# Attention with scores in runs of three head pairs, and one or two steps of context between the runs

### Which function is being tuned?

```python
qkv = einsum('bsd,de->bse', x, Wqkv);  q, k, v = split(qkv, 3)
q, k = layernorm_scale_only(q), layernorm_scale_only(k)      # then 16 heads of 32
scores = einsum('bshd,bthd->bhst', q / sqrt(32), k)
attn = softmax(where(causal, -inf, scores))
ctx = einsum('bhst,bthd->bshd', attn, v)
x = layernorm(x + ctx.reshape(B, S, 512) @ out_W)
h = silu(x @ Wg.T) * (x @ Wu.T);  x = layernorm(x + h @ Wd.T)
```

### Which lines change?

Scores are now issued by pair and not by step, in runs of three pairs (one and a half steps). Behind each run stands context: after runs with an even number that of two steps, after those with an odd number that of one. So a group has 96 runs instead of 144. Matmuls, exponentials, adds, masks and buffers are the same, as is the order on every other engine.

```diff
-            def scores(g, t):
+            def scores(g, u):
+
+                t, p = divmod(u, 2)
                 ch, kb = steps[t]
-                if t in first:
+                if p == 0 and t in first:
                     mine = q_chunks[q_buffer[ch]]
                     pe.wait_ge(q_in[q_buffer[ch]], 64 * len(mine) * g + 64 * (mine.index(ch) + 1))
-                if kb == ST * ch:
+                if p == 0 and kb == ST * ch:
                     pe.wait_ge(ones_ready, 1 + ch + 1)
                     pe.wait_ge(k_in[ch], 48 * g + 48)
-                for p in range(2):
-                    u = 2 * t + p
-
-                    pe.wait_ge(exped, 2 * NS * g + u + 1)
-                    for i in range(2):
...
+                u = 2 * t + p
+
+                pe.wait_ge(exped, 2 * NS * g + u + 1)
+                for i in range(2):
+                    h = 2 * p + i
+                    ins = pe.matmul(score[u % RING][:, i, cut(t):], kstk[0:ROWS, h, kb * P:(kb + 1) * P],
+                                    qstk[0:ROWS, q_buffer[ch], h, cut(t):], start=True, stop=True)
+                ins.then_inc(scored, 1)
...
+            def score_phase(g, k, after):
+
+                for u in range(RING * k, RING * k + RING):
+                    if u < 2 * NS:
+                        scores(g, u)
+                    elif after:
+                        scores(g + 1, u - 2 * NS)
+
+            def weigh_phase(g, k):
+
+                for t in ((3 * k // 2 - 2, 3 * k // 2 - 1) if k % 2 == 0 else (3 * (k // 2),)):
+                    weigh(g, t)
+                    if t - 2 in last:
+                        sum_total(g, last.index(t - 2))
+
             def group(g, after):
 
-                for t in range(NS):
-                    if t + LAG < NS:
-                        scores(g, t + LAG)
-                    elif after:
-                        scores(g + 1, t + LAG - NS)
-                    weigh(g, t)
-                    if t + LAG - T_LAG in last:
-                        sum_total(g, last.index(t + LAG - T_LAG))
+                for k in range(1, 2 * NS // RING + 1):
+                    score_phase(g, k, after)
+                    weigh_phase(g, k)
                 sum_total(g, NCH - 1)
 
-            for t in range(LAG):
-                scores(0, t)
+            score_phase(0, 0, False)
```

More of the change, by code:

```diff
@@ L515, in attend @@
     NA = len(adds)
-    assert NS % PB == 0 and 2 * NS % RING == 0
+    assert NS % PB == 0 and 2 * NS % RING == 0 and NS % 3 == 0
     NM = sum(diagonal(t) for t in range(NS))
```

### Where does the old version spend its time?

How to read it: one execution, slowest core, us unless ns; L and a number is a source line. 1 busy time by engine, 2 the same in 40 slices (tenths; PEclk the granted TensorE clock), 3 DMA queues, 4 the chain that set the end, 5 groups by cost and what they waited for, 6 DMA issues and landing times. The chain is left out here.

```text
span 2496.4 us, 38175 instructions
## 1 busy us (share of the span) xinstructions
PE 2370.9 (95%) x12610; PEld 1409.3 (56%) x12610; DVE 1846.2 (74%) x1765; ACT 1291.2 (52%) x1583; POOL 610.2 (24%) x410
## 2 busy tenths in 40 slices
PE   8999967999999999899999999969999999999997
PEld 6777732333333333333333333337888888888885
DVE  6555655999979999799997999973565565555654
ACT  3333335788888888778887788831111111111111
POOL 1111113633346333364331653300000000000000
PEclk9999968999999999999999999989999999999998
DMA  4444376110552105522036220054121110211100
GB/s 171 154 155 155 143 200 138 59 48 22 122 123 65 48 22 109 123 69 57 23 85 134 69 69 22 14 171 149 35 68 34 35 51 19 66 35 34 35 17 17
DMA packets 126432, 197.70 MB, mean 79 GB/s; under 512 B 14992, under 2 KB 39568, under 8 KB 126224
## 3 DMA queue, kind: packets, MB, share of 16 engines
q1 hardware_dynamic: 126224, 195.10, 27.7%
HBM read 122.70 MB, written 72.35 MB: 78 GB/s over the span
## 5 line engine op out<-in xcount | busy, mean ns | idle before, releaser
L905 ACT ACTIVATE probs<-score 128x1024 f32<-128x1024 f32 (+3 forms) x1152 | 1024.8, 956 | 253.2 <-PE score L822 229.6
L972 DVE TENSOR_TENSOR total<-total,probs 128x2048 f32<-128x2048 f32 (+3 forms) x464 | 1069.7, 2305 | 45.2 <-POOL probs L780 22.5
L822 PE MATMUL score<-qstk,kstk 98*128 98x512 f32 (+3 forms) x2304 | 664.1, 410 | 51.5 <-DMA kstk<-k_hi 19.0
L822 PEld LDWEIGHTS score<-qstk,kstk 98*128 98x128 f32 x2304 | 382.5, 191 | 547.2 <-ACT probs L905 436.5
L838 PE MATMUL ctx_acc<-probs,values 128*32 128x512 f32 (+3 forms) x4608 | 582.6, 578 | 19.5 <-POOL probs L780 19.5
L1309 ACT ACTIVATE hidden<-slot,gate_scale_sb 128x512 f32<-128x512 f32 x128 | 88.3, 690 | 625.0 <-PE slot L1238 625.0
L780 POOL TENSOR_SCALAR_AFFINE_SELECT probs<-probs 128x512 f32<-128x512 f32 x128 | 193.6, 1513 | 735.8 <-ACT probs L905 735.8
L1394 DVE SCALAR_TENSOR_TENSOR hidden<-slot,up_scale_sb,hidden 128x512 f32<-128x512 f32 x128 | 96.1, 750 | 261.8 <-ACT hidden L1309 261.8
L1180 POOL TENSOR_TENSOR rstd<-veps,minus_half 128x1 f32<-128x1 f32 x64 | 36.7, 574 | 803.9 <-DVE veps L1358 803.9
L838 PEld LDWEIGHTS ctx_acc<-probs,values 128*32 128x32 f32 x4608 | 91.7, 108 | 214.9 <-issue 179.5
L1238 PE MATMUL slot<-xt_hi,wg_sb 128*128 128x512 f32 x512 | 201.5, 394 | 5.2 <-issue 5.2
(11 more groups left out here) (102 smaller groups left out, 2198.9 us busy)
## 6 DMA issues: line engine op xcount, KB each, us to landing
qstk<-q_hi SPq DMA_DIRECT2D x64, 256.0 KB
kstk<-k_hi SPq DMA_DIRECT2D x64, 256.0 KB, 12.6
wq_int<-in_wq SPq DMA_DIRECT2D x48, 256.0 KB, 2.8
wq_float<-wq_f SPq DMA_DIRECT2D x48, 256.0 KB, 2.1
x_raw<-in_x_t SPq DMA_DIRECT2D x32, 256.0 KB, 3.5
v_rows<-v_out SPq DMA_DIRECT2D x32, 256.0 KB, 2.0
q_hi<-part_hi SPq DMA_DIRECT2D x32, 256.0 KB, 2.0
q_lo<-part_lo SPq DMA_DIRECT2D x32, 256.0 KB, 2.3
```

The costliest lines, as they stand in the source:

```text
L822: ins = pe.matmul(score[u % RING][:, i, cut(t):], kstk[0:ROWS, h, kb * P:(kb + 1) * P], qstk[0:ROWS, q_buffer[ch], h, cut(t):], start=True ...
L905: act.activation(probs[:, t % PB, 2 * p:2 * p + 2, cut(t):], score[u % RING][:, :, cut(t):], ACT.Exp).then_inc(exped, 1)
L972: dve.tensor_tensor(into, into, now, ALU.add).then_inc(added, 1)
```

### What were the times without the change?

| | us |
|---|---|
| time, median of 3 | 2505.08 (2499.78 to 2505.93) |
| span of the profiled execution | 2496.4 |
| TensorE busy in the span | 2370.9 (95%) |
| VectorE busy | 1846.2 (74%) |
| ScalarE busy | 1291.2 (52%) |
| GpSimd busy | 610.2 (24%) |
| exponential of a pair, mean of 1152 | 0.956 |
| VectorE's add to the total, mean of 464 | 2.305 |
| mask of a diagonal step, mean of 128 | 1.513 |

### Faster or slower?

New time over old: 0.9966, so close to no change.

| | before | changed |
|---|---|---|
| time, median of 11 runs each | 2505.08 us | 2495.92 us |
| ratio, 95% interval | | 0.9966 (0.9957 to 0.9976) |
| span of the profiled execution | 2496.4 us | 2491.5 us |

The change makes the kernel 9 us faster, 0.34%. Forecast were 22 us (2483 us, range 2458 to 2512): the time lies in the range and the sign is right, but less than half of the gain came.

The account below looks back on a forecast made before the run. In attention TensorE was taken to set the pace, with ScalarE and VectorE close behind. The terms 25 + 10 + 18 - 15 - 16 gave 22 us faster, 2483 us, range 2458 to 2512.

Parts of the forecast that it names:

- The price of a round trip: In attention, one TensorE change from scores to context and back was estimated at 0.4 us; 192 fewer give 77 us.
- Plain steps: In attention, three plain steps take 6.17 us instead of 6.36, limited by ScalarE; about 400 plain steps give 25 us.
- Steps with sums on TensorE: In attention, the 48 steps with sums on TensorE, where ScalarE has slack, give 10 us more.
- Diagonal steps: In attention, 128 diagonal steps give up to 18 us.
- 15 us lost to masks: Context follows its exponential sooner while a mask takes 1.51 us, so the 16.2 us wait for masks grows by about 15.
- VectorE was to take back 16 us: In attention, VectorE is busy 19.76 of 20 us; faster steps fill the six probability buffers, taking back 16 us.
- The strongest way to slower: Runs of three leave no score buffer free, ScalarE idles, TensorE waits; 0.3 us lost per run, 2543 us; slower 0.13.

### Why the direction was right and the gain less than half

The kernel went from 2505.08 to 2495.92 us, 9 us faster, where 22 were forecast. The main cause of the gain is what the prediction named: TensorE changes between scores and context 192 times less, and a change there and back costs time. Three steps that hold one such change less went from 7.24 to 6.89 us where TensorE alone sets the pace, and from 6.36 to 6.02 us on plain steps when half of each exponential was left out. So a change there and back is worth 0.34 us, some 65 us in all. The kernel shows 9, since the other engines stand close behind TensorE: in the two traces 16.8 us of the 65 came back between the seventh and the 142nd step of the four head groups, and the three ends of groups took 11.0 us more. The steps of the prediction that failed are the diagonal steps and the ends of groups, for which its sum had no term. For the counts below, these steps were taken three by three, in 180 triples; the order of work repeats every three steps.

- **The price of a round trip was estimated at 0.4 us; it is 0.34.** Nearly right. The Trainium skill, in TensorEngine Tiling (Array Packing), Key Properties, says that changing the tiling mode drains TensorE. The trace agrees in that the first context load comes 0.36 us behind the last score load at each change, in both kernels; that a drain fills this time was not measured by itself.
- **Plain steps: three were to take 6.17 us instead of 6.36, held by ScalarE through the three score buffers.** Right in mechanism and size: 6.20 us, with the third pair of a run waiting 0.34 us for ScalarE. With half of each exponential left out it was 6.02 us. What failed is the count. The sum gave this gain to 400 plain steps; only 56 triples, 168 steps, were plain throughout, and they brought 10.8 us, some 2.8 of them by a shorter stop for a mask ahead of the fourth chunk of queries.
- **Steps with sums on TensorE were to give 10 us more.** The 44 triples that hold them, plain steps included, gave 12.2 us. Where the sums stand behind the first context of a run the whole 0.35 us came back, in the second place 0.19.
- **Diagonal steps: up to 18 us gain, 15 us lost to masks.** This step failed. The 80 triples with a diagonal step took 6.1 us more, not 3 less. The named mechanism came, but smaller: a diagonal step that is the second context behind a run reaches TensorE before its mask is done, and the waits for masks in the triples with a diagonal first and third step rose from 1.4 to 7.7 us. The total of waits for masks does not show it (16.2 and 15.7 us), as the long stop ahead of the fourth chunk of queries was 8.7 us instead of 14.3 (in four traces with the old order in these steps and full adds it was 11.1 to 16.8, in three with the new one 8.7 to 11.4). Two losses were not foreseen. Three full-width exponentials that follow narrow ones became ScalarE's: triples that begin with a diagonal step went from 5.72 to 6.19 us, 7.4 us in all, and took 5.39 with half of each exponential left out. And at the start of the fifth and the eighth chunk, eight triples took 58.7 us instead of 53.7, with VectorE's adds halved 57.9 against 52.9: the third pair of a run waits 0.74 us for an exponential ahead of which ScalarE copies out the finished context.
- **VectorE was to take back 16 us by filling the six probability buffers.** The engine was right, the path was not. ScalarE's wait for VectorE's buffers fell from 4.4 to 1.3 us. With half of VectorE's adds left out in both orders the change gained 17 us, and 24.9 us within the groups instead of 16.8, so VectorE keeps about 8 us of the gain there. It does so by two paths: most by the masks, which GpSimd makes more slowly beside VectorE's adds, and less by TensorE's wait for the adds ahead of the sums of a chunk (7.1 us from 450 to 1600 us, against 0.3).
- **The ends of groups were missing from the sum.** In the two traces the three ends take 11.0 us more in the new order, with a granted clock of 0.78 to 0.87 of full speed instead of 0.87 to 1.00. How much of it the measured time holds is open: with the old order put back at the ends the kernel took 2487 us, 6 less than the changed one by ratios whose intervals overlap, but with the new order at the ends alone it took no more than before (ratio 1.0001). With the loops over head groups written out it is clear in the traces: the new order takes 15.9 us more at the three ends, 11.4 of them VectorE's, and the change as a whole turned into a loss of 7 us by the medians (2475.8 to 2483.2, with intervals that touch). With the loops, the stops of a jump give VectorE time to catch up, in either order; that reading fits the numbers and was not isolated.

That the forecast's 22 us lies near the 16.8 us traced within the groups is partly luck: it took too much off for VectorE and too little for diagonal steps.

The strongest way to slower, 0.3 us lost in every one of 384 runs of scores, did not come: a plain run waits 0.34 us in every second run only.

### What carries over to other kernels?

Longer runs of one kind of matmul do save the changes between them, 0.34 us each here, but count the gain only where the next engine has slack for it, stretch by stretch. A mean over the plain steps does not hold for the steps that mix with others or for the seams between loops. Where a reduction on a second engine is collected at the end of a block, a faster first engine waits for it there, even if that wait is nearly absent from the profile before. And an unchanged total of waits can hide a wait that moved: compare it place by place.

### What did the runs show of the hardware?

**GpSimd's work and VectorE's adds slow each other.** Timeline of the kernel before, ahead of the fourth chunk of queries:

```profile
745.40 1.99 POOL L768 TENSOR_TENSOR wq_square<-wq_f 128x512 f32<-128x512 f32 x1 [0.17 <-POOL wq_f L764]
...
747.53 3.15 POOL L771 TENSOR_TENSOR whole<-whole,wq_square 128x512 f32<-128x512 f32 x1
...
750.64 5.33 POOL L780 TENSOR_SCALAR_AFFINE_SELECT probs<-probs 128x512 f32<-128x512 f32 x2
...
753.45 1.93 PE L838 MATMUL ctx_acc<-probs,values 128*32 128x512 f32 x8 [2.90 <-POOL probs L780]
```

Two masks take 2.67 us each while VectorE adds without a pause, and the context waits 2.90 us for the first; every mask beside an idle VectorE took 0.64 us. The other way round, a full-width add of VectorE takes 2.29 us beside an idle GpSimd and 2.70 (median of 188) beside a busy one. The slow mask is not the whole wait. GpSimd also converts weights for the feed-forward here, six instructions from 736.38 to 750.64 us, and the first mask begins only behind them, though ScalarE had its probabilities ready at 748.05. Begun then, it would have ended at an estimated 750.7 us (748.05 + 2.67), about when the context was due. So the place of the conversions in GpSimd's queue is part of this stop; they were not moved in any run.

With half of VectorE's adds left out the six conversions took 12.4 us instead of 14.3, the mean mask fell from 1.51 to 1.08 us, the matmuls' waits for masks fell from 19.5 to 0.2 us, and the three steps there fell from 9.1 to 11.1 us to 6.1 to 6.2 in the four groups. These three steps and the next three give 21.8 of the 31.4 us by which the last context comes earlier in that trace. So VectorE's load costs TensorE time under GpSimd's name.

**A jump back of a long loop stops an engine for microseconds.** At the second and third end of a group ScalarE stood still for 7.4 and 7.9 us without a wait that the profile shows; with the loops written out the gap between its exponentials there is 0.18 us, and the kernel takes 27 us less. The Trainium skill, in Runtime: NRT & Kernel Launch, Instruction fetch mechanics, says that a taken branch outside the loaded instructions must fetch its target before the engine goes on. The runs agree in that the stops go with the jumps, and in that the two DMA queues of instructions moved 176 packets with the loops written out instead of 208; that a stop is one such fetch was not shown.
